# A three-stage attention loop: rope moved from GpSimd to VectorE, the gate folded into tanh, and four projections made of three fp32r passes

## The chip, the cores and the metric

The kernel runs on one core of one Trainium2 chip. The metric is the device time of one execution in microseconds (us). The profiled execution has a span and a time of its own beside the timed runs.

## The reference

Two layers over x of 4 batches x 256 positions x 256 features (T = 1024 tokens). Each layer is an attention and a feed-forward part, each behind a layer norm with a per-batch shift and scale, and added back with a gate. The change touches only the first layer's attention:

```
q, k, v = silu(x @ Wq), silu(x @ Wk), silu(x @ Wv);  z, a, b = x @ Wz, x @ Wa, x @ Wb
q, k, v = causal convolution over 4 positions, per feature           # 16 heads of 128 features
q, k    = q * cos + rot_half(q) * sin, the same for k;  q, k = q / |q|, k / |k|
for s in range(4):                                                   # key and value s positions back
    out += (dot(q, k_s) * scale * sigmoid(a_s * b)) * v_s
out = out * rsqrt(mean(out^2) over all heads) * norm_w * silu(z);  return out @ Wout
```

After it come a feed-forward with weights decoded from 4-bit indices, a softmax attention, and a mixture of experts.

## The kernel before, in words

Every engine has its own program; they meet at semaphores (`wait_ge`, `then_inc`). The first attention is a loop of 18 turns, one head a turn, written as `turn(h, hh, par, st)` on each engine. It is a software pipeline of three stages: turn h does stage 1 of head h (projections, silu, convolution, rope, squares), stage 2 of head h-1 (scores S, gate, A, turned v, output o) and stage 3 of head h-2 (the output turned feature-major and written to G). Turn 0 has stage 1 alone, turn 1 stages 1 and 2, turns 2 to 15 all three, turns 16 and 17 drain. Within a turn each engine executes its instructions strictly in the order written.

Tiles are 128 partitions x 1024 columns. Only the four lags 0 to 3 matter, so S is eight blocks of 128 x 128 near the diagonal and four strips of 3 columns (the seams), each multiplied by a band mask. PSUM holds slot(0) and slot(1) (1024 columns each; q and v go to slot 0, k, z and o to slot 1), the score blocks from bank 4 on, and bank 7 for the sums of squares. The order of one turn before:

- TensorE (PE): q (L530), transpose of the row sums (L536), transposes of sz for head h-2 (L542), k (L550) and v (L552), S (L561, L563), z token-major (L570), v turned (L577), sums of squares (L587), o (L597, L601). A projection is four fp32 matmuls of 512 columns (L515), which the trace shows as eight records.
- ScalarE (ACT): silu (L865) and first convolution tap (L875) of q; G for head h-2 (L885); silu and tap of k and of v; squares of q and k (L894); silu of z (L898); tanh of the gate (L900); v_tok (L908, 8 pieces); squares of o with their sums (L919, 8 pieces, in two halves, the second waiting for VectorE).
- VectorE (DVE): gate times mask (L1100, L1102); three taps each of q, k, v (L1086); A (L1118); the rope's sums (L1092); o times sz (L1136, 8 pieces).
- GpSimd (POOL): a times b (L1458 to L1466), one small power (L1473), the rope's two products for q and for k (L1479, L1482).
- SyncE (SP): the broadcast row of b, the two half swaps for the rope of q and of k, the weights of head h+2, and two fills for the mixture of experts.

`since(h, n)` is true in the loop's body and for h >= n. `by_halves` (L491) was there already for the second attention: it makes a product of three fp32r matmuls, lower weights by upper rows, upper by lower, upper by upper (L493 to L495).

## Time and profile before

| | |
|---|---|
| median of 3 runs | 1290.36 us (1282.28 to 1298.84) |
| profiled execution | time 1295.99 us, span 1294.2 us |
| busy in the span | PE 1116.0, DVE 840.9, ACT 535.9, POOL 493.1 us |
| first attention's turns | from about 51 to 517 us |

Busy time is a sum over instructions; an engine that waits is idle. L-numbers are lines of the kernel before. In rows of the timeline, `x8` merges eight instructions of one kind, and `[0.67 <-PE psum L515]` says that the engine had been idle for 0.67 us and what released it. PEclk is TensorE's granted clock as a share of full speed (1.00 is 2.4 GHz, 0.50 is 1.2 GHz).

### The profile page before, as it was taken

Reading aid. Unit: us, or ns where it says so; the run is one execution under the profiler, and the core shown is the slowest. Engines: PE = TensorE matmul, PEld = TensorE weight load, DVE = VectorE, ACT = ScalarE, POOL = GpSimd, SP = SyncE. Lnnn points to the kernel's source line nnn. Section 1 sums busy time; section 2 is a strip of 40 time slices with the busy share of each in tenths; the row PEclk is TensorE's granted clock in tenths of the full one; section 3 lists DMA queues with packets and bytes.
Section 4 is the critical chain, followed back from the end, with each engine's and each line's share of the span. In section 5 each row is a group of like instructions: output and inputs, shape, how many; then the busy total and the mean of one; then the engine's idle time right before and its main releaser. Section 6 shows DMA issues by size and latency. Waiting matters only on the chain.

```text
span 1294.2 us, 17161 instructions
## 1 busy us (share of the span) xinstructions
PE 1116.0 (86%) x5821; PEld 798.1 (62%) x5821; DVE 840.9 (65%) x1299; ACT 535.9 (41%) x1144; POOL 493.1 (38%) x274
## 2 busy tenths in 40 slices
PE   6979999999999996974995999999997976509996
PEld 4656666766666664432432899999996434208885
DVE  1499999999999994895114677788874013503344
ACT  1245566665566563990001555555552001103320
POOL 0167867888668773004001111111110000355661
PEclk8799999999999997997897999999998996859997
DMA  6144333343333331006000211111101000138854
GB/s 256 26 127 124 92 105 103 105 136 99 91 107 107 98 114 62 1 1 178 1 1 7 64 37 39 49 49 49 49 0 49 1 12 1 54 143 253 275 180 172
DMA packets 51349, 110.50 MB, mean 85 GB/s; under 512 B 7827, under 2 KB 30558, under 8 KB 50544
## 3 DMA queue, kind: packets, MB, share of 16 engines
q1 hardware_dynamic: 46704, 101.10, 25.5%
q0 software_dynamic: 4608, 8.94, 1.8%
q8 instruction: 20, 0.33, 0.1%
q14 instruction: 17, 0.14, 0.0%
HBM read 69.52 MB, written 27.89 MB: 75 GB/s over the span
## 4 chain that ended last, share of the span: by engine, by line
PE 49%; DVE 33%; issue 8%; ACT 5%; POOL 3%; DMA 1%; DVEq 1%; POOLq 0%; ACTq 0%; SPq 0%
DVE arena L1086 13%; PE psum L515 8%; PE psum L714 4%; PE psum L616 4%; PE psum L802 4%; DVE arena L1092 4%; PE psum L493 3%; PE psum L495 3%; PE psum L494 3%; PE psum L687 3%; DVE arena L1136 2%; PE psum L247 2%; PE psum L812 2%; POOL slot_rows L1520 2%; DVE arena L1183 2%
## 5 line engine op out<-in xcount | busy, mean ns | idle before, releaser
L1086 DVE SCALAR_TENSOR_TENSOR arena<-arena,par_in 128x1024 f32<-128x1024 f32 x144 | 273.4, 1899 | 31.5 <-ACT arena L875 18.6
L515 PE MATMUL psum<-h_t,arena 128*128 128x512 f32 x384 | 174.4, 605 | 0.0
L284 POOL TENSOR_TENSOR small<-small 128x8 f32<-128x8 f32 x6 | 9.9, 1643 | 325.4 <-DVE small L275 309.1
L515 PEld LDWEIGHTS psum<-h_t,arena 128*128 128x128 f32 x384 | 71.9, 194 | 82.1 <-issue 82.1
L616 PE MATMUL psum<-G,arena 128*128 128x512 f32 x256 | 112.1, 600 | 2.7 <-DVE G L1275 1.5
L1482 POOL TENSOR_TENSOR arena<-arena,cst 128x1024 f32<-128x1024 f32 x32 | 104.8, 3274 | 2.2 <-DMA arena<-arena 2.2
L1479 POOL TENSOR_TENSOR arena<-arena,cst 128x1024 f32<-128x1024 f32 x32 | 102.0, 3189 | 5.0 <-DVE arena L1086 5.0
L1497 POOL TENSOR_TENSOR arena_r<-arena,arena_r 128x512 fp32r<-128x512 f32 x16 | 21.2, 1325 | 217.0 <-ACT arena_r L969 217.0
L958 ACT ACTIVATE arena<-psum,small 128x256 f32<-128x256 f32 x128 | 59.2, 472 | 85.8 <-DVE small L1223 85.7
L919 ACT ACTIVATE arena<-psum,small 128x128 f32<-128x128 f32 x128 | 45.2, 366 | 105.4 <-PE psum L601 70.5
L616 PEld LDWEIGHTS psum<-G,arena 128*128 128x128 f32 x256 | 49.2, 193 | 64.2 <-issue 64.2
L1528 POOL DMA_INDIRECT out_rows<-arena x64 | 62.2, 972 | 46.7 <-DVE arena L1368 25.1
L493 PE MATMUL psum<-arena_r 128*128 128x256 f32 x256 | 77.8, 304 | 1.5 <-DVE arena_r L1248 1.5
L494 PE MATMUL psum<-arena_r 128*128 128x256 f32 x256 | 73.4, 287 | 0.0
L495 PE MATMUL psum<-arena_r 128*128 128x256 f32 x256 | 73.4, 287 | 0.0
L1092 DVE TENSOR_TENSOR arena<-arena 128x1024 f32<-128x1024 f32 x32 | 71.3, 2227 | 0.0
L865 ACT ACTIVATE arena<-psum 128x1024 f32<-128x1024 f32 x48 | 49.4, 1030 | 44.5 <-PE psum L515 44.5
L587 PE MATMUL psum<-arena,cst 128*16 128x128 f32 x512 | 58.9, 273 | 4.0 <-ACT arena L894 4.0
L714 PE MATMUL psum<-arena,h_t 128*128 128x128 f32 x512 | 62.2, 275 | 0.0
L1473 POOL TENSOR_TENSOR small<-small 128x16 f32<-128x16 f32 x16 | 61.1, 3818 | 2.6 <-DVE small L1110 2.6
L714 PEld LDWEIGHTS psum<-arena,h_t 128*128 128x128 f32 x512 | 60.7, 192 | 1.5 <-DVE arena_r L1241 0.2
L802 PE MATMUL psum<-arena 128*128 128x256 f32 x256 | 61.4, 383 | 0.0
(196 smaller groups left out, 2471.4 us busy)
## 6 DMA issues: line engine op xcount, KB each, us to landing
arena<-arena SPq DMA_DIRECT2D x64, 256.0 KB, 3.5
arena<-in_w_moe SPq DMA_DIRECT2D x32, 384.0 KB, 3.8
slot_rows<-nowhere SPq DMA_DIRECT2D x16, 576.0 KB, 5.6
arena<-slot_rows SPq DMA_DIRECT2D x32, 288.0 KB, 3.8
arena<-in_w_qkvz SPq DMA_DIRECT2D x16, 512.0 KB, 5.0
arena<-b_rows SPq DMA_DIRECT2D x16, 512.0 KB, 3.6
arena<-in_qkv_codes SPq DMA_DIRECT2D x16, 384.0 KB, 3.1
arena<-in_qkv_scales SPq DMA_DIRECT2D x64, 96.0 KB, 3.0
```

The costliest lines, as they stand in the source:

```text
L493: nc.tensor.matmul(dst, w_l, x_h, start=start, stop=False, skip_group_check=True)
L494: nc.tensor.matmul(dst, w_h, x_l, start=False, stop=False, skip_group_check=True)
L495: return nc.tensor.matmul(dst, w_h, x_h, start=False, stop=stop, skip_group_check=True)
L515: i = nc.tensor.matmul(dst[0:rows, n * 512:n * 512 + 512], w(k), h_t[:, k * T + n * 512:k * T + n * 512 + 512], start=(k == 0), stop=(k == ...
L616: i = nc.tensor.matmul(bank(2 * m + n), w[:, h * D + m * P:h * D + m * P + P], G[:, h * T + n * 512:h * T + n * 512 + 512], start=(h == 0) ...
L714: i = nc.tensor.matmul(slot(0)[:, t * P:t * P + P], h_t[:, k * T + t * P:k * T + t * P + P], w(2, k), start=(k == 0), stop=(k == KC - 1))
L802: i = nc.tensor.matmul(bank(2 + 2 * (e % 2) + j)[:, 0:CAP], we[e % WRING][:, k * D + j * P:k * D + j * P + P], xT[e % 2][:, k * CAP:(k + 1 ...
L1086: nc.vector.scalar_tensor_tensor(by_batch(dst), by_batch(u[s])[:, :, j:j + S], par_in[:, bass.ds(M_CW + (w * H + h) * TAPS + j, 1)], by_ba ...
L1092: nc.vector.tensor_tensor(rot[s], rot[s], sw[s], ALU.add).then_inc(sg("a0_rope_" + s), 1)
L1479: nc.gpsimd.tensor_tensor(by_batch(rot[s]), by_batch(c_[s]), over_tiles(cos_t, B), ALU.mult)\
L1482: nc.gpsimd.tensor_tensor(by_batch(sw[s]), by_batch(sw[s]), over_tiles(sin_t, B), ALU.mult)\
L1528: nc.gpsimd.indirect_dma_start(out_rows, bass.IndirectOffsetOnAxis(place.bitcast(I32)[:, c:c + 1], 0), eo[e % RING][:, r * D:(r + 1) * D], ...
```

## The change

- Rope: all six passes for q and k go to DVE. POOL keeps only the small power.
- Gate: tanh(a * b / 2) takes a as its scale, eight ACT pieces of 128 or 131 columns, straight from the broadcast b. The product on POOL is gone. The seams lie beside their blocks now (131 columns a block, WIDE), so the mask is one pass, and the four seam matmuls are gone.
- Projections: q, k, v and z by `by_halves`, twelve fp32r matmuls each. The rows are split once (ACT copies, DVE subtracts), the weights once a head: `upper0` on ACT, `lower0` on DVE. z is now feature-major like the others.
- Output: ACT squares o, then copies o times 1/|q| into `on` (8 pieces each). PE turns `on`, and DVE multiplies what it turned by norm_w and silu(z) into G.
- Order: on PE, S comes before v; v and z follow it. The expert index tables and W_out are loaded after the loop's last turns.

The core of the diff (PE, ACT, DVE; then what SP and POOL lose):

```diff
@@ tensor
-                    pe.wait_ge(sg(f"a0_w{par}"), 16 * (hh + 1))
+                    pe.wait_ge(sg("a0_w_lo"), h + 1)
                     ...
-                    project(slot(0), lambda k: w(0, k), P).then_inc(sg("a0_q"), 1)
+                    project0(slot(0), 0).then_inc(sg("a0_q"), 1)
                 if 3 in st:
-                    pe.wait_ge(sg("a0_g"), h - 1)
+                    pe.wait_ge(sg("a0_on"), h - 1)
                     pe.wait_ge(sg("a0_A"), h - 1)
                     for i in range(NT):
-                        t = nc.tensor.transpose(s_block(i), sz[par][:, i * P:i * P + P], ident)
+                        t = nc.tensor.transpose(g_block(i), on[:, i * P:i * P + P], ident)
                     t.then_inc(sg("a0_gT"), 1)
                 if 1 in st:
                     ...
-                        pe.wait_ge(sg("a0_g"), h - 1)
-                        pe.wait_ge(sg("a0_sqo"), h - 1)
-                    project(slot(1), lambda k: w(1, k), P).then_inc(sg("a0_k"), 1)
-                    pe.wait_ge(sg("a0_silu_q"), h + 1)
-                    project(slot(0), lambda k: w(2, k), P).then_inc(sg("a0_v"), 1)
+                        pe.wait_ge(sg("a0_on"), h - 1)
+                    project0(slot(1), 1).then_inc(sg("a0_k"), 1)
                 if 2 in st:
                     ...
                         pe.wait_ge(sg("a0_gT_sb"), h - 1)
                         pe.wait_ge(sg("a0_A"), h - 1)
                     for i in range(NT):
-                        nc.tensor.matmul(s_block(i), kr[...], qr[:, i * P:i * P + P], start=True, stop=True)
-                    for b in range(B):
-                        i = nc.tensor.matmul(s_seam(b), ...)
-                    i.then_inc(sg("a0_S"), 1)
+                        m = nc.tensor.matmul(s_block(i), kr[...], qr[:, i * P:i * P + WIDE], start=True, stop=True)
+                    m.then_inc(sg("a0_S"), 1)
+                if 1 in st:
+                    pe.wait_ge(sg("a0_silu_q"), h + 1)
+                    project0(slot(0), 2).then_inc(sg("a0_v"), 1)
                 if 1 in st:
                     pe.wait_ge(sg("a0_silu_k"), h + 1)
-                    for t in range(NT): ...
+                    project0(slot(1), 3).then_inc(sg("a0_z"), 1)
@@ scalar
+            def upper0(h, hh, par):
+                act.wait_ge(sg(f"a0_w{par}"), 16 * (hh + 1))
+                if since(h, 1):
+                    act.wait_ge(sg("a0_z"), h)
+                nc.scalar.activation(w_hi, wh[par], ACT.Copy).then_inc(sg("a0_w_hi"), 1)
-                if 3 in st:
-                    act.wait_ge(sg("a0_gT"), h - 1)
-                    nc.scalar.activation(G[:, bass.ds((h - 2) * T, T)], psum[...], ACT.Copy, scale=...)
                     ...
                     nc.scalar.activation(sz[par], slot(1), ACT.Silu).then_inc(sg("a0_silu_z"), 1)
-                    act.wait_ge(sg("a0_ab"), h + 1)
-                    nc.scalar.activation(gate, gate, ACT.Tanh, scale=0.5).then_inc(sg("a0_tanh"), 1)
+                if 4 in st:
+                    upper0(h + 1, hh + par, 1 - par)
                 if 2 in st:
                     ...                                   (v_tok, as before)
+                if 1 in st:
+                    act.wait_ge(sg("a0_b"), 16 * (h + 1))
+                    ...
+                    for i in range(NT):
+                        n = P if i % 2 else WIDE
+                        m = nc.scalar.activation(gate[:, i * WIDE:i * WIDE + n], b_all[:, i * P:i * P + n], ACT.Tanh,
+                                                 scale=a_tok[:, bass.ds(h * NT + i, 1)])
+                    m.then_inc(sg("a0_tanh"), 1)
+                if 2 in st:
                     act.wait_ge(sg("a0_o"), h)
                     ...
-                        if i == NT // 2:
-                            m.then_inc(sg("a0_sqo_lo"), 1)
-                            act.wait_ge(sg("a0_g_hi"), h)
                     ...                                   (8 squares of o, now into on)
                     m.then_inc(sg("a0_sqo"), 1)
+                    act.wait_ge(sg("a0_sqo"), h)
+                    for i in range(NT):
+                        c = slice(i * P, i * P + P)
+                        m = nc.scalar.activation(on[:, c], slot(1)[:, c], ACT.Copy, scale=rqk[1 - par][:, i:i + 1])
+                    m.then_inc(sg("a0_on"), 1)
@@ vector
+            def lower0(h, par):
+                dve.wait_ge(sg("a0_w_hi"), h + 1)
+                nc.vector.tensor_tensor(w_lo[par], wh[par], w_hi.bitcast(F32), ALU.subtract).then_inc(sg("a0_w_lo"), 1)
                 ...                                       (gate mask; conv q; ssq_s)
+                if 3 in st:
+                    dve.wait_ge(sg("a0_gT"), h - 1)
+                    nc.vector.scalar_tensor_tensor(G[:, bass.ds((h - 2) * T, T)], psum[:, 4 * 512:4 * 512 + T],
+                                                   par_in[:, bass.ds(M_NW + h - 2, 1)], sz[par], ALU.mult, ALU.mult)\
+                        .then_inc(sg("a0_gT_sb"), 1)
                 ...                                       (conv k; A, now two instructions)
-                    conv(2, "v", cv[par])
-                    rope("q")
+                    cos_part("q")
+                    cos_part("k")
+                    sin_part("q")                         (product and sum)
+                    conv(2, "v", cv[par])
                     ...                                   (row sums)
-                    for n in range(NT): ...               (8 pieces of o times sz)
-                    rope("k")
+                if 4 in st:
+                    lower0(h + 1, 1 - par)
+                if 1 in st:
+                    sin_part("k")
@@ sync
-                    sp.wait_ge(sg("a0_gm"), h)
-                sp.dma_start(gate[:, 0:T], b_rows[...]).then_inc(sg("a0_b"), 16)
+                    sp.wait_ge(sg("a0_tanh"), h)
+                sp.dma_start(b_all, b_rows[...]).then_inc(sg("a0_b"), 16)
                 ...
             sp.wait_ge(sg("a0_z"), H)
+            (the three loads of lut_idx, from the start of the program)
+            sp.wait_ge(sg("a0_gm"), H)
             sp.dma_start(wout, a["w_out"]).then_inc(sg("in_wout"), 16)
@@ gpsimd
-                    (a_head copy, seams and blocks of the gate; for q and k: rot = c * cos, sw = sw * sin)
```

## Rows read from the trace of the kernel before

**Rows 1.** Busy time by engine in a stretch of the turns.

```profile
200.00:300.00 100.00, 95.65 (x574) 66.62 (x573) 94.81 (x90) 58.97 (x134) 79.77 (x30) 1.00 0.37 107
```

Its columns: stretch, length; busy us of PE, PEld, DVE, ACT, POOL; PEclk, DMA share, GB/s.

**Rows 2.** Timeline of ACT: silu of q in turns 0, 1, 2, then the loop's end.

```profile
55.21 1.02 ACT L865 ACTIVATE arena<-psum 128x1024 f32<-128x1024 f32 x1 [4.49 <-PE psum L515]
...
85.04 1.02 ACT L865 ACTIVATE arena<-psum 128x1024 f32<-128x1024 f32 x1 [5.88 <-PE psum L515]
...
107.74 1.03 ACT L865 ACTIVATE arena<-psum 128x1024 f32<-128x1024 f32 x1
...
488.87 0.37 ACT L919 ACTIVATE arena<-psum,small 128x128 f32<-128x128 f32 x1 [4.34 <-PE psum L601]
...
515.48 1.11 ACT L885 ACTIVATE G<-psum,par_in 128x1024 f32<-128x1024 f32 x1 [0.95 <-PE psum L542]
```

**Rows 3.** Timeline of ACT through turn 5, in order.

```profile
191.04 1.15 ACT L875 ACTIVATE arena<-arena,par_in 128x1024 f32<-128x1024 f32 x1 [0.28 <-ACT arena L865]
...
197.29 1.02 ACT L865 ACTIVATE arena<-psum 128x1024 f32<-128x1024 f32 x1 [1.11 <-PE psum L515]
...
198.46 1.15 ACT L875 ACTIVATE arena<-arena,par_in 128x1024 f32<-128x1024 f32 x1
...
203.54 1.03 ACT L898 ACTIVATE arena<-psum 128x1024 f32<-128x1024 f32 x1 [0.39 <-PE psum L570]
...
205.42 2.16 ACT L908 ACTIVATE arena<-psum,small 128x128 f32<-128x128 f32 x8
...
211.93 0.37 ACT L919 ACTIVATE arena<-psum,small 128x128 f32<-128x128 f32 x1 [4.34 <-PE psum L601]
...
213.22 0.21 ACT L919 ACTIVATION_READ_ACCUMULATOR arena<-psum,small  x1
...
217.03 1.04 ACT L865 ACTIVATE arena<-psum 128x1024 f32<-128x1024 f32 x1
```

**Rows 4.** Timeline of DVE: taps of turn 5 and of turn 1.

```profile
192.37 1.28 DVE L1086 SCALAR_TENSOR_TENSOR arena<-arena,par_in 128x1024 f32<-128x1024 f32 x1 [0.69 <-ACT arena L875]
...
203.13 7.87 DVE L1086 SCALAR_TENSOR_TENSOR arena<-arena,par_in 128x1024 f32<-128x1024 f32 x3
```

```profile
81.79 3.91 DVE L1086 SCALAR_TENSOR_TENSOR arena<-arena,par_in 128x1024 f32<-128x1024 f32 x3
```

**Rows 5.** Groups by line: a DVE pass with a PSUM operand, second attention.

```profile
L1241 DVE SCALAR_TENSOR_TENSOR arena_r<-psum,par_in,arena_r 128x1024 fp32r<-128x1024 f32 x32 | 41.1, 1283 | 17.4 <-ACT arena_r L975 13.5 <-ACT arena_r L984 3.8
```

**Rows 6.** Timeline of PE in turns 5 and 6.

```profile
197.09 1.95 PE L561 MATMUL psum<-arena 128*128 128x128 f32 x16
...
204.31 3.67 PE L587 MATMUL psum<-arena,cst 128*16 128x128 f32 x32
...
216.62 1.09 PE L542 MATMUL psum<-cst,arena 128*128 128x128 f32 x8 [1.08 <-DVE arena L1136]
...
217.54 7.03 PE L515 MATMUL psum<-h_t,arena 128*128 128x512 f32 x16
```

**Rows 7.** Timeline of PE: fp32r matmuls of 512 columns, second attention.

```profile
858.92 0.39 PE L494 MATMUL psum<-lut_w_r,arena_r 128*128 128x512 f32 x1
...
859.15 0.39 PE L495 MATMUL psum<-lut_w_r,arena_r 128*128 128x512 f32 x1
```

**Rows 8.** TensorE's clock in two stretches without or with little work (columns as Rows 1).

```profile
69.00:70.00 1.00, 0.00 (x0) 0.00 (x0) 1.00 (x1) 0.00 (x0) 0.15 (x1) 1.00 0.00 0
79.00:80.00 1.00, 0.43 (x2) 0.44 (x3) 1.00 (x3) 0.17 (x1) 0.00 (x0) 0.79 0.00 0
```

**Rows 9.** Timeline of PE in turns 0 and 1, behind its two longest waits.

```profile
71.37 1.92 PE L587 MATMUL psum<-arena,cst 128*16 128x128 f32 x16 [4.00 <-ACT arena L894]
...
79.56 0.47 PE L536 MATMUL psum<-cst,arena 128*128 128x128 f32 x1 [2.64 <-DVE arena L1125]
...
79.83 8.61 PE L515 MATMUL psum<-h_t,arena 128*128 128x512 f32 x16
```

**Rows 10.** DMA issues by line: size and time to landing.

```profile
arena<-in_w_out SPq DMA_DIRECT2D x1, 2048.0 KB, 10.2
```

More of the change, by code:

```diff
@@ L20 @@
 PAD = TAPS - 1
-BAND = T + B * PAD
+WIDE = P + PAD
+BAND = NT * WIDE
 INTER, LUT = 688, 16
@@ L113, in build @@
         ident, ones, inv_d = cst[:, C_ID:C_ID + P], cst[:, C_ONE:C_ONE + P], cst[:, C_INV:C_INV + P]
-        strict, mask, seam = cst[:, C_STRICT:C_STRICT + P], cst[:, C_MASK:C_MASK + P], cst[:, C_SEAM:C_SEAM + PAD]
+        strict = cst[:, C_STRICT:C_STRICT + P]
+        band = cst[:, C_MASK:C_MASK + WIDE]
         cos_t, sin_t = cst[:, C_COS:C_COS + S], cst[:, C_SIN:C_SIN + S]
@@ L325, in slot, with s_block, g_block @@
             return psum[:, i * T:i * T + T]
-        def s_block(i):
+        def s_block(i, n=WIDE):
+            o = (4 + i // 3) * 512 + (i % 3) * WIDE
+            return psum[:, o:o + n]
+        def g_block(i):
             return psum[:, 4 * 512 + i * P:4 * 512 + i * P + P]
-        def s_seam(b):
-            return psum[:, 4 * 512 + T + b * PAD:4 * 512 + T + b * PAD + PAD]
         def turns0(eng, turn):
-            turn(0, 0, 0, (1,))
-            turn(1, 0, 1, (1, 2))
-            with eng.Fori(1, H // 2) as i:
-                turn(2 * i, i, 0, (1, 2, 3))
-                turn(2 * i + 1, i, 1, (1, 2, 3))
+            turn(0, 0, 0, (1, 4))
+            turn(1, 0, 1, (1, 2, 4))
+            with eng.Fori(1, H // 2 - 1) as i:
+                turn(2 * i, i, 0, (1, 2, 3, 4))
+                turn(2 * i + 1, i, 1, (1, 2, 3, 4))
+            turn(H - 2, H // 2 - 1, 0, (1, 2, 3, 4))
+            turn(H - 1, H // 2 - 1, 1, (1, 2, 3))
             turn(H, H // 2, 0, (2, 3))
@@ L734, in turn1 @@
                     m.then_inc(sg("a1_o"), 1)
-            pe.wait_ge(sg("in_lo"), KC)
+            pe.wait_ge(sg("in_lo"), 2 * KC)
             turns1(pe, turn1)
@@ L910, in turn @@
                     m.then_inc(sg("a0_v_tok"), 1)
+                if 1 in st:
+                    act.wait_ge(sg("a0_b"), 16 * (h + 1))
+                    if since(h, 1):
+                        act.wait_ge(sg("a0_gm"), h)
+                    for i in range(NT):
[4 more added lines that the diff above has]
+                if 2 in st:
                     act.wait_ge(sg("a0_o"), h)
                     if since(h, 2):
-                        act.wait_ge(sg("a0_sqo"), h - 1)
+                        act.wait_ge(sg("a0_gT"), h - 1)
                     for i in range(NT):
-                        if i == NT // 2:
-                            m.then_inc(sg("a0_sqo_lo"), 1)
-                            act.wait_ge(sg("a0_g_hi"), h)
-                        m = nc.scalar.activation(junk[:, i * P:i * P + P], slot(1)[:, i * P:i * P + P], ACT.Square, scale=rqk[1 - par][:, i:i + 1],
+                        c = slice(i * P, i * P + P)
+                        m = nc.scalar.activation(on[:, c], slot(1)[:, c], ACT.Square, scale=rqk[1 - par][:, i:i + 1],
                                                  accum_out=ss_all[:, bass.ds((h - 1) * NT + i, 1)])
                     m.then_inc(sg("a0_sqo"), 1)
+                    act.wait_ge(sg("a0_sqo"), h)
+                    for i in range(NT):
+                        c = slice(i * P, i * P + P)
+                        m = nc.scalar.activation(on[:, c], slot(1)[:, c], ACT.Copy, scale=rqk[1 - par][:, i:i + 1])
+                    m.then_inc(sg("a0_on"), 1)
+            for k in range(KC):
+                act.wait_ge(*norm("n0", "out", k))
+                nc.scalar.activation(chunk(hh_h, k), chunk(h_t, k), ACT.Copy).then_inc(sg("in_hi"), 1)
+            upper0(0, 0, 0)
             turns0(act, turn)
```

142 lines of the change are left out of this document (60 added, 82 removed), and 4 rows, old and new, of the table REUSED.

## The prediction

> **What bounds the kernel now.** I read the busy times by stretch first. In the turns PE and DVE are both busy 95% of the time, POOL 80%, ACT 59% [rows 1]. That looks like two bounds, and both are softer than they seem. DVE's share is inflated by POOL: three taps take 3.91 us when POOL is quiet and 7.87 us while POOL runs the rope [rows 4], so DVE's real work is far below its busy time. So the share cannot tell what the change is worth; the order of the waits can. I therefore took the timeline of ACT through one turn [rows 3]. ACT begins head h with silu of q directly after the last square of o of head h-1, with no idle time (217.03), although it is idle 4.34 us earlier for PE's o. One loop of waits therefore already passes through ACT: silu of q, ..., o, squares of o, silu of the next q. From the o of turn 5 (211.93) to that of turn 15 (488.87) [rows 2, 3] it is 276.9 us, 27.7 us a turn. The new kernel keeps this loop and rearranges what lies on it, so I follow that loop link by link, then ask whether an engine's sum of work is longer.
>
> **What is relieved.** On PE a projection is eight records in half of 7.03 us [rows 6], 3.5 us. By halves it is twelve matmuls 0.23 us apart [rows 7]: 2.8 us. Each saves 0.7 us, and the four seam matmuls vanish. PE's sum becomes 4 x 2.8 + S 1.8 + turned o 1.1 + turned v 1.0 + sums of squares 3.6 + o 4.0 + 0.1 = 22.8 us. DVE gets nine taps at 3.9 for three, ten passes of some 1.25 (mask, G, A, six of rope, lower weights) [rows 4, 5] and 0.4 of small ones: 24.6 us. Both are under 27.7, and POOL's 80% falls away with the stretched taps. If sums of work set the pace, this is a gain; that is the first rival.
>
> **What the loop costs.** I start at silu of q of turn h, at 0.
> - Silu to tap is 1.17 us (197.29 to 198.46) [rows 3]; tap start to DVE's first tap is 1.33 (191.04 to 192.37) [rows 3, 4]. DVE starts its taps of q at 2.5.
> - The three taps of q, then the small clamp: 3.9. 6.4.
> - New on the path: DVE multiplies turned o of head h-2 into G, one pass with a PSUM operand, 1.28 [rows 5] plus 0.05 to hand over: 7.75. Before, ACT did this right behind its tap of q, ahead of DVE's taps. The turned o itself is ready at 1.1, since PE turns `on` as soon as ACT has it.
> - PE may start S only then, because S overwrites the banks that G is read from. S is 16 records, 1.95 us with the tail of the last [rows 6], 1.8 to the start of what follows. 9.6. PE had ended k at 3.9 and sat idle for 3.8 us.
> - New on the path: v now stands behind S. 2.8, and 0.2 to ACT: 12.6. Before, silu of v started 197.29 - 189.72 = 7.6 us after silu of q (189.72 being one turn, 27.31, before 217.03) [rows 3]. Its delay is 5.0 us.
> - ACT in order: silu, 1.17 to the tap, then five starts 1.0 apart (square, square, silu of z, upper0, v_tok; from 203.54 to 205.42 lie two such passes, and the taps take 1.15), then v_tok's 2.16 [rows 3]. Sum 8.3, of which 0.95 is upper0, new on the path: 20.9. PE would be ready for o at about 19.8 (z, turned v, sums of squares behind v), so o waits for ACT.
> - o: 0.1 and 4.0. Squares of o start at 25.0. Tanh, 8 pieces like v_tok, 2.2, ends at 23.1 and is hidden in ACT's wait for o; if a piece took 0.5 us rather than 0.27 it would cost nothing still.
> - Squares of o: four pieces take 1.5 us (211.93 to 213.43) [rows 3], eight 2.9 with the accumulator's last read. New: the wait for the squares and eight copies like v_tok, 2.2. `on` is ready at 30.1, and only then ACT turns to silu of the next q, which PE finished at 28.
>
> So a turn takes **30.1 us against 27.7**. DVE (24.6) and PE (22.8) have slack in it: DVE's rope of k ends some 5 us before the next taps of q, and rope's swaps land while the taps of k run. SP's queue gains no transfer in a turn: b waits for tanh rather than the mask, and its landing has ten us before its use.
>
> **The ends.** Start: before PE's first q the rows and the weights must be split. Three passes on ACT (2.9) and one more on DVE (1.3) come in, 0.3 of it beside PE's turning of a, and q takes 0.7 less: +3.2 us on the 55.21 of the first silu [rows 2]. Turn 0 took 29.8 us (55.21 to 85.04) with the rope stretched by POOL [rows 2]. Now DVE's chain is: taps q, k, v 11.6, cosines 2.4, sine and sum 2.5, lower0 1.3, then q, silu and tap again, 23.1, and 1.6 for the slow clock that this spot has (below): -5.1. Turn 1 took 22.7 [rows 2] and by the same links without G is 25.0: +2.3. From silu of q in turn 2 to the squares of o in turn 15 it was 381.1 us [rows 2]; it becomes 13 x 30.1 plus 24.1 (no upper0 in the last) = 415.4: +34.3. The drain from there to G's last pass was 27.7 (488.87 to 516.59) [rows 2]. Now it is squares and copies 5.1, turn 1.2, G 1.3, S 1.8, turned v 1.2, v_tok 2.2, o 4.1, squares and copies 5.1, turn 1.2, G 1.3 = 24.5, and 5 at half clock as before: +1.8. The index tables and W_out, moved behind the turns, start with z of turn 15; W_out takes 10.2 us to land [rows 10], the tables as long, and the drain is 29 us, so they are hidden; exposed they would cost up to 10. Everything behind is unchanged. Sum at full clock: 3.2 - 5.1 + 2.3 + 34.3 + 1.8 = **+36.5 us**.
>
> **TensorE's clock.** Before, PE never idles long in the steady turns and the clock stays at 1.00 [rows 1]. Now it would idle twice a turn, about 2.3 us (waiting for `on`) and 3.8 us (waiting for G), with only turned o and k between. The rows allow both answers: in the 4.00 us of idleness that end at 71.37 the clock stayed 1.00, while at the end of the 2.64 before 79.56 it fell [rows 8, 9]. The 16 records that followed that fall took 8.61 rather than 7.03 us [rows 6, 9]: 1.6 us a fall. It hits S and v, both on the path; a fall in the first gap only slows turned o and k, which have 3.8 us to spare. Bounds: 0, and 3.2 a turn (two falls that count). I take a fall in every second turn, 14 x 0.5 x 1.6 = 11 us, since the rows stand one for one. The Trainium skill speaks against the change here: "TensorE: Matmul & The Clock Gate", section "HAM oscillation — how this bites in real kernels", tells of a loop in which a wait for data in each iteration re-throttled the array each iteration. By that rule all 14 turns would pay; that is the third rival, and this trace supports it only half.
>
> The profiled execution's own time is 1295.99 us, so it becomes 1296.0 + 36.5 + 11 = 1343.5, a ratio of 1.0366. The median of the runs shown lies 5.6 us lower; by the ratio the forecast is **1338 us**.
>
> **The rivals.**
> 1. The sums of work decide: DVE 24.6 a turn and some 1.5 us of waiting for the tap behind lower0, q and silu, 26.1. 13 x -1.6 = -21, the start and turn 0 -2, turn 1 and the drain about 0: -23, or 1267 us; without the waiting 1247. For it: POOL's contention is large and goes [rows 4]. Against it: ACT's order closes the loop through o already today. It needs v or G off the path, and I see no way for that.
> 2. The loop as worked out, but the clock holds: 1296 + 36.5, or 1327. For it: the idleness at 69 us. Its lower end, should my handovers be 0.6 us a turn too dear, is 1318.
> 3. The clock falls in every turn, once (+22) or twice (+45): 1349 to 1372.
> 4. The change relieves but loses the gain exactly: upper0 and the copies hide, because PE and not ACT comes last before o. Then the turn is 28 to 29 and the time 1300 to 1315. It decides if ACT's pieces run faster than their rows; unlikely.
>
> **How the numbers follow.** Forecast (falls in some turns, 1330 to 1348) 0.40; rival 2 0.20; rival 3 0.20; rival 4 0.10; rival 1 0.10, half of it faster than 2%. Two per cent, 1264.6 and 1316.2 us, is about what a measurement of this kernel tells from no change. Rival 4, a tenth of rival 2 and half of rival 1 fall within it, 0.17; rival 1's lower half is faster, 0.05; the rest slower, 0.78. The range leaves out rival 1, the lower half of rival 4 and the upper third of rival 3: 1306 to 1364.
>
> **What would show it.** A turn of about 30 us between silus of q. ACT: silu of v 12.6 us after silu of q; no idle time before silu of q; an idle 1 to 2 us before the squares of o, released by PE. PE: idle 3 to 4 us before S, released by DVE's pass into G, and before the turned o, released by ACT's copies. DVE near 80% busy with taps at 1.2 us; POOL almost idle. PEclk below 1.00 in the turns. Wrong would be: DVE without idle time (rival 1), o waiting for the sums of squares (rival 4), or a wait for weights, b or index tables that I held to be covered.

## The result, and the profile after

| | before | changed |
|---|---|---|
| median | 1287.9 us (4 runs, 1282.28 to 1298.84) | 1358.7 us (4 runs, 1353.82 to 1359.47) |
| ratio | | 1.0531 (95% interval 1.0455 to 1.0607): slower |
| profiled execution: span | 1294.2 us | 1357.7 us |
| busy PE, DVE, ACT, POOL | 1116.0, 840.9, 535.9, 493.1 us | 1098.4, 802.4, 588.4, 211.1 us |

PE, DVE and POOL are all busy for less time than before, and the kernel is 5% slower. (The ratio is taken over all the runs; the two medians alone would give 1.055.) The forecast was 1338 us (1306 to 1364).

L-numbers in this part are those of the kernel that the row is from. In the changed kernel L877 is silu and L887 the tap behind it, L1123 the three other taps, L1154 the new pass into G, L554 the turning of `on`, L570 S, L500 to L502 the three passes of a projection, L867 `upper0`, L1113 `lower0`, L936 the squares of o, L942 the copies into `on`.

Busy time in two stretches of the turns, changed kernel (columns as in [rows 1]):

```profile
200.00:300.00 100.00, 79.59 (x428) 62.70 (x426) 72.85 (x70) 62.28 (x163) 8.70 (x3) 0.90 0.32 94
300.00:400.00 100.00, 80.55 (x436) 63.33 (x435) 73.10 (x69) 61.81 (x166) 8.70 (x3) 0.91 0.32 94
```

Against [rows 1], PE fell from 95.65 to 79.59, DVE from 94.81 to 72.85, and the clock from 1.00 to 0.90. No engine is full: an order of waits sets the pace. The group of the taps in the page shows what did get better:

```profile
L1123 DVE SCALAR_TENSOR_TENSOR arena<-arena,par_in 128x1024 f32<-128x1024 f32 x144 | 184.8, 1284 | 116.4 <-ACT arena L887 104.1
```

A tap takes 1284 ns on average, where three took 7.87 us beside POOL's products in [rows 4]. But DVE is idle 116.4 us before its taps, nearly all of it for ACT.

One turn of the loop, from the timeline of all engines in the changed kernel. The reader is to go down the rows and see who released whom:

```profile
237.44 0.37 ACT L936 ACTIVATE arena<-psum,small 128x128 f32<-128x128 f32 x1 [1.77 <-PE psum L606]
...
240.37 2.18 ACT L942 ACTIVATE arena<-psum,small 128x128 f32<-128x128 f32 x8
242.39 1.08 ACT L877 ACTIVATE arena<-psum 128x1024 f32<-128x1024 f32 x1
...
242.60 1.09 PE L554 MATMUL psum<-cst,arena 128*128 128x128 f32 x8 [2.20 <-ACT arena L942]
...
245.07 4.14 DVE L1123 SCALAR_TENSOR_TENSOR arena<-arena,par_in 128x1024 f32<-128x1024 f32 x3 [7.20 <-ACT arena L887]
...
249.22 1.28 DVE L1154 SCALAR_TENSOR_TENSOR G<-psum,par_in,arena 128x1024 f32 x1
...
250.75 3.83 PE L570 MATMUL psum<-arena 128*128 128x131 f32 x16 [4.25 <-DVE G L1154]
...
258.10 1.03 ACT L877 ACTIVATE arena<-psum 128x1024 f32<-128x1024 f32 x1 [9.23 <-PE psum L502]
...
263.22 1.05 ACT L867 ACTIVATE arena_r<-arena 128x1024 fp32r<-128x1024 f32 x1
264.16 2.17 ACT L917 ACTIVATE arena<-psum,small 128x128 f32<-128x128 f32 x8
...
266.16 2.49 ACT L927 ACTIVATE arena<-arena,small 128x131 f32<-128x131 f32 x8
```

Silu of q starts at 242.39 directly behind the copies, with no idle time in its row, though PE had ended q at 240.3. Its tap releases DVE, DVE's three taps and the pass into G release S at 250.75, v follows S, and ACT stands idle 9.23 us until v is there at 258.10: 15.7 us after silu of q, where it was 7.6 before. In [rows 3] the idle time before silu of v was 1.11 us.

The same as totals, in the view of waits over the turns from 112 to 525 us (engine, line and what it waited for: us in total, times, longest):

```profile
ACT arena L877 <- PE psum L502: 125.9, 26, 9.2
DVE arena L1123 <- ACT arena L887: 85.3, 14, 7.6
...
PE psum L570 <- DVE G L1154: 40.7, 13, 4.3
...
PE psum L554 <- ACT arena L942: 27.0, 13, 2.2
...
ACT arena L936 <- PE psum L606: 22.9, 13, 1.8
```

Each of PE, DVE and ACT waits for another in every turn. That is what a closed loop of waits looks like: nobody is full.

Where the 63.5 us of span are, by ACT's starts of silu of q (turns 0, 1, 2 and 15 of the changed kernel):

```profile
62.67 1.03 ACT L877 ACTIVATE arena<-psum 128x1024 f32<-128x1024 f32 x1 [6.58 <-PE psum L502]
...
88.15 1.03 ACT L877 ACTIVATE arena<-psum 128x1024 f32<-128x1024 f32 x1 [10.18 <-PE psum L502]
...
112.96 1.08 ACT L877 ACTIVATE arena<-psum 128x1024 f32<-128x1024 f32 x1
...
525.21 1.08 ACT L877 ACTIVATE arena<-psum 128x1024 f32<-128x1024 f32 x1
```

| stretch | before | changed | difference | forecast |
|---|---|---|---|---|
| to the first silu of q | 55.21 | 62.67 | +7.5 | +3.2 |
| turn 0 | 21.8 | 25.5 | +3.7 | -5.1 |
| turn 1 | 30.8 | 24.8 | -6.0 | +2.3 |
| silu q of turn 2 to squares of o of turn 15 (548.95) | 381.1 | 436.0 | +54.9 | +34.3 and 11 for the clock |
| from there to G's last pass | 27.7 | 30.4 | +2.7 | +1.8 |

The second row of [rows 2], at 85.04, is silu of k of turn 1 and not silu of q, as that heading and the prediction have it. In the kernel before, silu of q of turn 1 is this row of ACT's timeline, and silu of k comes only after the transpose of the row sums at 79.56 [rows 9]:

```profile
76.96 1.03 ACT L865 ACTIVATE arena<-psum 128x1024 f32<-128x1024 f32 x1 [3.77 <-PE psum L515]
```

So the two turns took 21.8 and 30.8 us before, not 29.8 and 22.7. The sum of the two is the same, and the sum of the forecast does not suffer: -2.8 for both together, measured -2.2.

The differences sum to 62.8; 0.7 us are left for all that stands behind the attention. Thirteen turns from 112.96 to 525.21 are 31.71 us each. They are not alike: the first eight take 31.8 to 33.0 us, the next four 30.4 to 30.5, the last 31.3. In S one sees why (timeline of PE, one row each of turns 5, 6 and 10 of the changed kernel):

```profile
218.92 3.44 PE L570 MATMUL psum<-arena 128*128 128x131 f32 x16 [2.71 <-DVE G L1154]
...
250.75 3.83 PE L570 MATMUL psum<-arena 128*128 128x131 f32 x16 [4.25 <-DVE G L1154]
...
380.43 2.04 PE L570 MATMUL psum<-arena 128*128 128x131 f32 x16 [2.79 <-DVE G L1154]
```

S takes 3.4 to 3.8 us in 9 of these 13 turns and 2.04 in the other four. The windows of the turn at 242.39 show the clock itself (columns as in [rows 8]):

```profile
243.00:247.00 4.00, 3.50 (x19) 2.60 (x17) 1.78 (x2) 2.08 (x3) 0.00 (x0) 1.00 0.00 0
247.00:251.00 4.00, 0.25 (x1) 0.28 (x2) 3.85 (x5) 1.71 (x2) 1.54 (x1) 0.77 0.15 34
251.00:255.00 4.00, 4.00 (x18) 3.91 (x19) 3.63 (x4) 0.00 (x0) 1.36 (x1) 0.50 0.37 97
```

1.00 while k runs, a fall during the idle time before S, then half speed (1.2 GHz) for all of S and the begin of v.

### The profile page after: what moved, and what is told of

It reads as the page before. It is cut to its first block, busy times and chain, and to the rows that moved or that the text cites. A ratio compares the mean times of both kernels' runs of the same rounds, so it can differ in the third digit from the quotient of the medians.

```text
span 1357.7 us, 16763 instructions
## 1 busy us (share of the span) xinstructions
PE 1098.4 (81%) x5565; PEld 827.9 (61%) x5565; DVE 802.4 (59%) x1269; ACT 588.4 (43%) x1386; POOL 211.1 (16%) x164
## 3 DMA queue, kind: packets, MB, share of 16 engines
q1 hardware_dynamic: 46704, 101.10, 24.6%
## 4 chain that ended last, share of the span: by engine, by line
PE 62%; DVE 16%; ACT 9%; issue 7%; POOL 3%; DMA 1%; ACTq 0%; DVEq 0%; POOLq 0%; SPq 0%
PE psum L500 6%; PE psum L502 6%; PE psum L501 6%; PE psum L720 4%; PE psum L622 4%; PE psum L592 4%; PE psum L808 4%; PE psum L570 4%; PE psum L522 3%; PE psum L602 3%; ACT arena L936 3%; DVE arena L1123 3%; PE psum L693 2%; ACT arena L942 2%; PE psum L251 2%
## 5 line engine op out<-in xcount | busy, mean ns | idle before, releaser
L1123 DVE SCALAR_TENSOR_TENSOR arena<-arena,par_in 128x1024 f32<-128x1024 f32 x144 | 184.8, 1284 | 116.4 <-ACT arena L887 104.1
L500 PE MATMUL psum<-lut_w_r,arena_r 128*128 128x512 f32 x384 | 166.6, 434 | 22.5 <-DVE arena_r L1113 12.4
L501 PE MATMUL psum<-lut_w_r,arena_r 128*128 128x512 f32 x384 | 159.2, 415 | 0.0
L502 PE MATMUL psum<-lut_w_r,arena_r 128*128 128x512 f32 x384 | 158.2, 412 | 0.0
L1496 POOL TENSOR_TENSOR small<-small 128x16 f32<-128x16 f32 x16 | 47.4, 2961 | 468.2 <-DVE small L1151 448.5
L877 ACT ACTIVATE arena<-psum 128x1024 f32<-128x1024 f32 x48 | 50.0, 1042 | 155.3 <-PE psum L502 155.3
L500 PEld LDWEIGHTS psum<-lut_w_r,arena_r 128*128 128x128 f32 x384 | 78.7, 205 | 43.0 <-issue 18.8
L502 PEld LDWEIGHTS psum<-lut_w_r,arena_r 128*128 128x128 f32 x384 | 77.2, 201 | 19.2
L501 PEld LDWEIGHTS psum<-lut_w_r,arena_r 128*128 128x128 f32 x384 | 78.5, 204 | 15.2
L570 PE MATMUL psum<-arena 128*128 128x131 f32 x256 | 48.8, 366 | 44.3 <-DVE G L1154 44.3
L500 PE MATMUL psum<-arena_r 128*128 128x256 f32 x256 | 77.6, 303 | 1.5 <-DVE arena_r L1290 1.5
L570 PEld LDWEIGHTS psum<-arena 128*128 128x128 f32 x256 | 45.7, 273 | 50.5 <-issue 50.4
L502 PE MATMUL psum<-arena_r 128*128 128x256 f32 x256 | 73.2, 286 | 0.0
```

The lines of the kernel that those rows point to most:

```text
L500: nc.tensor.matmul(dst, w_l, x_h, start=start, stop=False, skip_group_check=True)
L501: nc.tensor.matmul(dst, w_h, x_l, start=False, stop=False, skip_group_check=True)
L502: return nc.tensor.matmul(dst, w_h, x_h, start=False, stop=stop, skip_group_check=True)
L570: m = nc.tensor.matmul(s_block(i), kr[:, i * P:i * P + P], qr[:, i * P:i * P + WIDE], start=True, stop=True)
L877: nc.scalar.activation(by_batch(u[s])[:, :, PAD:PAD + S], by_batch(slot({"q": 0, "k": 1, "v": 0}[s])), ACT.Silu).then_inc(sg("a0_silu_" + ...
L1123: nc.vector.scalar_tensor_tensor(by_batch(dst), by_batch(u[s])[:, :, j:j + S], par_in[:, bass.ds(M_CW + (w * H + h) * TAPS + j, 1)], by_ba ...
```

## The experiments

All edits are on top of the changed kernel. Kernels that ran together share a chip and its runs of the kernel before (median 1294.88 us for the first four, 1291.68 for the next four, 1295.79 for the last three), so across groups the ratios are compared, beside the changed kernel's 1.0531. "Turn" is the mean over the 13 steady turns of the profiled execution.

| run | median us | ratio to before (95%) | turn |
|---|---|---|---|
| v ahead of S | 1302.41 | 1.0062 (1.0038 to 1.0085) | 27.54 |
| G pass ahead of the taps | 1287.25 | 0.9931 (0.9902 to 0.9960) | 26.44 |
| copies ahead of squares | 1341.66 | 1.0352 (1.0311 to 1.0394) | 30.70 |
| PE kept busy | 1337.60 | 1.0352 (1.0320 to 1.0384) | 30.41 |
| copies made twice | 1387.56 | 1.0733 (1.0663 to 1.0803) | 33.37 |
| cosine products twice | 1368.20 | 1.0579 (1.0522 to 1.0636) | 31.90 |
| plain fp32 projections | 1355.81 | 1.0478 (1.0417 to 1.0540) | 31.82 |
| G and copies first, lower rows early | 1248.29 | 0.9648 (0.9593 to 0.9703) | 24.33 |
| rope's products on POOL | 1376.92 | 1.0613 (1.0562 to 1.0665) | 32.40 |
| the best order, products on POOL | 1293.99 | 0.9987 (0.9966 to 1.0009) | 27.03 |
| the best order, plain fp32 | 1255.04 | 0.9678 (0.9631 to 0.9725) | 25.03 |

### v ahead of S

The same instructions on PE, two lines moved:

```diff
                     project0(slot(1), 1).then_inc(sg("a0_k"), 1)
+                if 1 in st:
+                    pe.wait_ge(sg("a0_silu_q"), h + 1)
+                    project0(slot(0), 2).then_inc(sg("a0_v"), 1)
                 if 2 in st:
                     ...                                   (S)
-                if 1 in st:
-                    pe.wait_ge(sg("a0_silu_q"), h + 1)
-                    project0(slot(0), 2).then_inc(sg("a0_v"), 1)
```

> PE does v before S again, one move of two lines. My theory (the loop silu q, taps q, G, S, v, silu v, ..., o, squares, copies, next silu q sets the turn, which is 31.7 us now) expects silu of v at 7 instead of 12.6 to 15.7 us after silu of q, PE's idle time before S down from 4.3 to about 1.5 us, a turn of 27 us (S, z, turned v, sums of squares, o behind G) and a time of about 1295 us. The rival that the turn is set by the sum of work on an engine (no instruction is added or removed) or by the fp32r passes expects the time unchanged, 1350 to 1360.

1302.41 us, 4.5% below the changed kernel by the ratios, with no instruction less. ACT and PE in one turn:

```profile
332.37 1.08 ACT L877 ACTIVATE arena<-psum 128x1024 f32<-128x1024 f32 x1
...
339.31 1.02 ACT L877 ACTIVATE arena<-psum 128x1024 f32<-128x1024 f32 x1 [0.47 <-PE psum L502]
```

```profile
340.74 2.04 PE L573 MATMUL psum<-arena 128*128 128x131 f32 x16 [1.46 <-DVE G L1154]
```

Silu of v starts 6.9 us after silu of q rather than 15.7, S waits 1.46 rather than 4.25 us, and the next silu of q comes at 359.12. The place of v alone is worth 4.2 us a turn.

### The G pass ahead of the taps of q

On DVE the block of L1154 moves ahead of the taps of q. It needs only the turned o, which PE has 1.1 us after `on`:

```diff
+                if 3 in st:
+                    dve.wait_ge(sg("a0_gT"), h - 1)
+                    nc.vector.scalar_tensor_tensor(G[:, bass.ds((h - 2) * T, T)], psum[:, 4 * 512:4 * 512 + T], ...)
                 ...                                       (taps and clamp of q)
-                if 3 in st:
-                    dve.wait_ge(sg("a0_gT"), h - 1)
-                    nc.vector.scalar_tensor_tensor(G[:, bass.ds((h - 2) * T, T)], psum[:, 4 * 512:4 * 512 + T], ...)
```

> DVE writes G (turned o times norm_w times silu z) before the taps of q instead of behind them. My theory expects S to start right behind k, 4 us after silu of q instead of 8.4, o to wait for ACT's v_tok only, and a turn of 26 to 27 us; time about 1290 us. DVE is then near its own sum of 24.6 us, so a little idle time before the taps of q remains. The rival (sums of work, or the order on DVE does not matter because DVE idles 7 us anyway before the taps) expects no change, 1350 to 1360.

1287.25 us; the whole loss is gone, again with no instruction less. DVE and PE, around silu of q at 352.62:

```profile
354.12 1.28 DVE L1147 SCALAR_TENSOR_TENSOR G<-psum,par_in,arena 128x1024 f32 x1 [1.45 <-PE psum L554]
355.32 1.27 DVE L1123 SCALAR_TENSOR_TENSOR arena<-arena,par_in 128x1024 f32<-128x1024 f32 x1
```

```profile
356.56 1.96 PE L570 MATMUL psum<-arena 128*128 128x131 f32 x16
```

The taps start 2.70 us after silu of q, where it was 2.68, so they lose nothing, and S starts 3.9 us after silu of q, right behind k and without idle time, rather than 8.4. The two runs together refute the first rival of the prediction as a reading of the changed kernel: its sums of work are the same in both.

### The copies ahead of the squares

ACT copies o into `on` straight from PSUM; the squares are taken from `on` one turn later, between the tap of k and silu of v:

```diff
+                if 3 in st:
+                    act.wait_ge(sg("a0_gT"), h - 1)
+                    for i in range(NT):
+                        m = nc.scalar.activation(on[:, c], on[:, c], ACT.Square, accum_out=ss_all[...])
                 ...
-                    for i in range(NT):
-                        m = nc.scalar.activation(on[:, c], slot(1)[:, c], ACT.Square, scale=rqk[1 - par][:, i:i + 1],
-                                                 accum_out=ss_all[...])
                     ...                                   (the eight copies)
```

> ACT copies o into its normalised form first, and takes the squares from that copy in the next turn, between the tap of k and silu of v, where ACT is idle 6 us or more. The same work, but 2.9 us of squares leave the loop. My theory expects 2.9 us a turn less, 14 turns: 41 us, about 1318; silu of q starts 2.3 us behind o instead of 5.1, and there PE's q (2.8 behind o) may become the later one, which would limit the gain to 2.2 us a turn, 1328. The rival that ACT's sum of work matters expects no change; that PE's work or DVE's sets the turn also expects none.

1341.66 us: a gain of 1.7% by the ratios, smaller than expected (1318 to 1328 us). ACT in one turn, then PE's S:

```profile
294.23 2.18 ACT L946 ACTIVATE arena<-psum,small 128x128 f32<-128x128 f32 x8 [1.67 <-PE psum L606]
...
297.31 1.03 ACT L877 ACTIVATE arena<-psum 128x1024 f32<-128x1024 f32 x1 [0.90 <-PE psum L502]
```

```profile
305.62 3.83 PE L570 MATMUL psum<-arena 128*128 128x131 f32 x16 [4.65 <-DVE G L1158]
```

The squares left the path (2.9 us), but two things gave most of it back. Silu of q now waits 0.90 us for PE's q, which was the next late thing. And PE waits 4.65 us before S, S takes 3.83 in every turn, and the clock of the stretch 300 to 400 is 0.88.

### PE kept busy

In PE's two idle stretches, fp32 matmuls of 256 columns into a bank that nobody reads, four ahead of the turned o and eight behind k:

```diff
+                if 3 in st and 1 in st:
+                    pe.wait_ge(sg("a0_A"), h - 1)
+                    for n in range(4):
+                        nc.tensor.matmul(bank(6, 256), ident, h_t[:, 0:256], start=True, stop=True)
                 ...                                       (turned o, k)
+                if 3 in st and 1 in st:
+                    for n in range(8):
+                        nc.tensor.matmul(bank(6, 256), ident, h_t[:, 0:256], start=True, stop=True)
```

> Twelve fp32 matmuls of 256 columns that nobody reads (0.43 us each at full clock) fill PE's two idle stretches in each turn: four before the turned o, eight behind k, up to S. They delay nothing that is on the loop as long as they fit, and keep PE busy. The clock term of my theory expects the granted clock at 1.00 through the turns, S in 1.9 us instead of 3.8, and 1.6 to 2.6 us a turn less: 1323 to 1337 us. If the clock costs nothing on the loop the time stays; if PE's sum of work sets the turn, 5 us of more work a turn make it 70 us longer.

1337.6 us. The filling is work for nothing, and the kernel is 1.7% (ratios) faster for it. PE's S, and the stretch 300 to 400:

```profile
329.87 2.04 PE L577 MATMUL psum<-arena 128*128 128x131 f32 x16 [0.80 <-DVE G L1161]
```

```profile
300.00:400.00 100.00, 93.02 (x535) 74.26 (x534) 78.19 (x75) 63.12 (x155) 9.65 (x4) 1.00 0.33 97
```

Clock 1.00, S 2.04 in place of 3.4 to 3.8, and a turn of 30.41 us, just what the four undisturbed turns of the changed kernel took. So the clock's share of the turn is 31.71 - 30.41 = 1.3 us. PE is 93% busy here, which by itself says nothing of a bound.

### The copies made twice

The eight copies into `on` are made a second time, behind a wait for the first eight. If they lie on the loop, the turn grows by what they take.

> ACT's eight copies of o into its normalised form are made twice, 2.2 us more ACT work behind the squares (and 0.1 for the wait between). My theory has them on the loop, also in the drain: 16 x 2.3 = 37 us longer than the changed kernel, about 1396 us. ACT is the engine with most idle time but one, so by the rival in which sums of work set the turn nothing happens (1359).

1387.56 us; by the ratios the second copies cost 1.9%, some 26 us, where 37 were expected. The turn went from 31.71 to 33.37, +1.7. Like turns show the full price: of the seven turns whose S ran at full clock, six took 32.6 to 32.7 us (the last of the 13 took 31.8), against 30.4 to 30.5 in the changed kernel, +2.2, just what the copies take. The mean grows by less because S fell to half clock in 6 of the 13 turns here, and in 9 there. The copies are on the path.

### The cosine products twice

DVE makes both cosine products a second time: 2.4 us and the waits, some 2.7 us more work a turn on an engine that is 73% busy.

> DVE makes both cosine products of the rope twice, 2 x 1.3 = 2.7 us more DVE work a turn (with the waits between). My theory has DVE idle some 7 us before the taps of q and the cosines off the loop: no change, at most 5 us, 1359 to 1364. The rival that DVE, with six rope passes more, sets the turn expects 16 x 2.7 = 43 us, 1402.

1368.2 us, 0.5% more by the ratios, and the intervals overlap. The steady turn is 31.90 against 31.71, and even that 0.2 is the clock: the turns without a fall took 30.4 to 30.5 us in both. So 2.7 us of work on DVE cost nothing there. The rest is in turns 0 and 1, where silu of q of turn 2 starts at 119.70 rather than 112.96; there DVE's work is the pace, as the prediction's chain for turn 0 had it. In the steady turn DVE only idles less ahead of its taps of q, 58.2 / 12 = 4.9 us on average (3.35 in the row below), where the changed kernel had 85.3 / 14 = 6.1:

```profile
313.37 4.14 DVE L1123 SCALAR_TENSOR_TENSOR arena<-arena,par_in 128x1024 f32<-128x1024 f32 x3 [3.35 <-ACT arena L887]
```

### Plain fp32 projections in the changed order

`by_halves` is undone for the loop: four fp32 matmuls of 512 columns each, and neither `upper0` nor `lower0` in it.

```diff
-                            i = by_halves(dst[:, n * 512:n * 512 + 512], w_hi[:, w], w_lo[par][:, w], hh_h[:, c], hh_l[:, c],
-                                          k == 0, k == KC - 1)
+                            i = nc.tensor.matmul(dst[:, n * 512:n * 512 + 512], wh[par][:, w], h_t[:, c],
+                                                 start=(k == 0), stop=(k == KC - 1))
```

> The four projections are four plain fp32 matmuls again (3.5 instead of 2.8 us each); upper0 and lower0 are gone in the loop (the first weights' upper copy and the split of the rows at the start remain). PE gets 2.8 us more work a turn, ACT and DVE one pass less each. On the loop: v +0.7, upper0 -0.95; PE comes 1.4 later before o than it did and then holds it up by 0.3. My theory expects the same time within 10 us, 1350 to 1369, and fewer falls of the clock may pull it lower. The rival in which PE's sum sets the turn, so that three passes are worth their saved time, expects 45 us longer, about 1400.

1355.81 us; its interval overlaps that of the changed kernel. What the three passes save at v (0.7 us), `upper0` takes back on ACT (0.95 us). In the changed order they bring nothing measurable; in turns without a fall of the clock it is 30.4 to 30.5 us with them and 30.6 to 30.7 without.

### Both repairs of the order, and the lower rows early

The G pass first, the copies ahead of the squares, and `lower0` of the next head moved ahead of DVE's taps of v, so that PE's next q doesn't wait for it.

```diff
                 ...                                       (rope)
+                if 4 in st:
+                    lower0(h + 1, 1 - par)
+                if 1 in st:
                     ...                                   (taps of v, row sums)
-                if 4 in st:
-                    lower0(h + 1, 1 - par)
```

> G before the taps of q (e2), copies first and squares a turn later (e3), and lower0 on DVE ahead of the taps of v, so that the next q does not wait for it. By the loop the turn would be 23.5 us; DVE's own 24.6 to 25.5 then sets it. Against e2 (26.4 a turn) that is 1 to 2 us a turn less: 1260 to 1275 us, and DVE's idle time before its taps near zero. If the loop through ACT were still what sets e2, the gain would be 2.9 a turn, 1247. If e2 is set by PE (22.8 and its waits), nothing is gained, 1287.

1248.29 us, 3.5% faster than the kernel before and 8.4% faster than the changed one. DVE through the begin of a turn (silu of q at 301.56), then the stretch 300 to 400:

```profile
304.31 1.28 DVE L1151 SCALAR_TENSOR_TENSOR G<-psum,par_in,arena 128x1024 f32 x1
305.50 1.27 DVE L1127 SCALAR_TENSOR_TENSOR arena<-arena,par_in 128x1024 f32<-128x1024 f32 x1
```

```profile
300.00:400.00 100.00, 93.64 (x566) 74.01 (x565) 95.52 (x92) 78.50 (x205) 15.33 (x4) 1.00 0.41 118
```

DVE's rows follow each other without a bracket of idle time but 0.15 us between dependent taps. The turn is 24.33 us, and the prediction's sum of DVE's work was 24.6. Here the first rival comes true as far as these rows tell: once the order is mended, DVE's sum of work decides. No run changes DVE's work alone in this order. With DVE at 95.52 it has little left to give.

### The rope's products back on POOL, in both orders

The cosine and sine products of q and k go back to GpSimd, once in the changed kernel and once in the mended one.

> The changed kernel with one part undone: POOL makes the rope's four products again, DVE only the two sums (that of q behind the taps of v, as before). My theory has DVE with 7 us of idle time in the changed kernel's turn, which POOL's contention (taps of 7.9 instead of 4.1 us while POOL works) eats, but the loop through ACT only meets DVE at the taps of q, while POOL is then idle or nearly so: the same time within 10 us in the steady turns, and up to 10 us longer in turns 0 and 1, where DVE sets the pace; 1355 to 1372. If moving the rope was worth DVE's relief by itself, undoing it costs 14 x 3 or more: over 1400.

> The same undone in the reordered kernel of e8, whose turn of 24.4 us is DVE's own work. There the contention should count: DVE loses 4.8 us of products a turn and gains the stretching of its taps by POOL's 13 us; the kernel before had 25.7 us of DVE busy in a turn with such a mix. My theory expects a turn of 26 to 28 us, 1270 to 1300 us. If the place of the rope is worth nothing here either, 1248.

In the changed kernel: 1376.92 us, a turn of 32.40 rather than 31.71, and silu of q of turn 2 at 122.50 rather than 112.96. In the mended one: 1293.99 us, a turn of 27.03 rather than 24.33. Taps of v beside POOL's products and taps of q without them, from the timeline of DVE in the first of the two:

```profile
302.12 7.96 DVE L1123 SCALAR_TENSOR_TENSOR arena<-arena,par_in 128x1024 f32<-128x1024 f32 x3 [3.59 <-ACT arena L887]
...
319.48 4.14 DVE L1123 SCALAR_TENSOR_TENSOR arena<-arena,par_in 128x1024 f32<-128x1024 f32 x3 [4.65 <-ACT arena L887]
```

The contention of [rows 4] is there again, 7.96 against 4.14. But in the changed order it costs the steady turn nothing: these turns alternate between 31.8 and 33.0 us, and so do the first eight of the changed kernel (32.4 on average in both). The 0.7 us between the means are the clock's, since S fell in all 13 turns here and in 9 there; the intervals of the two kernels overlap. The rope's place counts only in turns 0 and 1, which take 60.4 rather than 50.3 us.

In the mended order it is worth 2.7 us a turn, 3.5% of the kernel. Not all of that is DVE's work: the turns there swing between 23.4 and 34.0 us, DVE is not full, and the clock is below 1.00:

```profile
200.00:300.00 100.00, 91.46 (x529) 72.07 (x528) 88.32 (x67) 72.65 (x192) 57.00 (x20) 0.94 0.40 115
```

How the 2.7 us divide between the slower DVE and the falls of the clock that its lateness brings is open. That is where the expected gain went: it was real, and in the changed order DVE spent it idling.

### Plain fp32 projections in the mended order

The order of the mended kernel (G pass and copies first) with the projections of the kernel before.

> The reordered kernel of e8 with plain fp32 projections (upper0 and lower0 gone from the loop). PE's work becomes 22.8 + 2.8 = 25.6 us a turn, DVE's 23.2. My theory, in which e8 is set by sums of work, expects PE to set the turn: 25.7 to 26.5 us, 18 to 30 us longer, 1266 to 1278. If three passes are worth nothing here, as in e7, 1248, or less by DVE's saved pass (1231).

1255.04 us, better than expected; the interval overlaps the mended kernel's. The stretch 300 to 400:

```profile
300.00:400.00 100.00, 100.00 (x485) 60.27 (x485) 89.32 (x85) 72.83 (x197) 15.54 (x4) 1.00 0.41 118
```

PE is the bound, at 100.00, and a turn takes 25.03 us. So three passes are worth 0.7 us a turn at best; nearly all of the gain over the kernel before needs the rope off POOL and the mended order together, since the mended order with the products on POOL stands at 0.9987. What the gate in tanh and the new output passes are worth by themselves no run shows.

## Why the prediction was right, and what was off

- **The kernel before.** The prediction sees a loop of waits through ACT closed "already today" and takes the old turn of 27.7 us for that loop's. The trace does not bear that out. The chain that ended last, from 150 to 260 us of the kernel before, is two thirds DVE's:

```profile
by line: DVE arena L1086 41.1%; PE psum L515 12.5%; DVE arena L1092 12.3%; issue 9.3%; DVE arena L1136 7.6%; DVE arena L1118 4.5%; ACT arena L875 4.2%; PE psum L542 4.0%; ACT arena L865 3.8%; DVEq L1086 1.5%; DVE arena L1125 0.7%; DVE small
```

  It runs from o times sz through PE's k and silu of k to DVE's taps, A, the stretched taps of v and the rope's sum. So the old turn was set by DVE's work beside POOL's, which the change does relieve; the loop through ACT is what the new order made longer than that. The forecast of the new turn did not rest on this reading, since its links were added up by themselves.
- **The loop.** "a turn takes **30.1 us against 27.7**" at full clock: the turns without a fall took 30.4 to 30.5, and 30.41 with PE kept busy. The links are those of the trace: silu of q without idle time, S released by DVE's pass into G, v behind S, turned o released by the copies, an idle 1.77 us before the squares of o. DVE was 73% busy rather than near 80. Off by 0.3 us: the taps start 2.68 rather than 2.5 us after silu of q, three taps take 4.14 with 0.15 us between each two where 3.9 was taken from turn 1, and S takes 2.04.
- **The two new links.** Shown one at a time: v behind S costs 4.2 us a turn, G behind the taps 5.3, each with the clock that it spoils. Either alone brings back most of the loss, since both stand in one chain, taps, G, S, v.
- **The clock.** The step "I take a fall in every second turn, 14 x 0.5 x 1.6 = 11 us" was too small. S ran at half clock in 9 of 13 turns, and the turns' excess over 30.45 us sums to 412.25 - 395.85 = 16.4 us, 1.3 a turn or 1.8 a slow S. The measured 1358.7 us lies within the stated range, but outside the 1330 to 1348 of the forecast's own case and inside the 1349 to 1372 of the third rival, a fall in every turn. The turns are between the two: eight in a row had a fall, then four had none. By the Trainium skill ("TensorE: Matmul & The Clock Gate", section "HAM oscillation — how this bites in real kernels") a loop whose matmuls waited for data in each iteration lost the clock in each; this trace agrees in 9 of 13 turns. The filling matmuls confirm the cause. Why it spares four turns stays open: their idle time before S, 2.6 to 2.8 us, is like that of the odd turns before them (2.7), whose S was slow.
- **The start.** "+3.2" became +7.5. 2.5 of it lies in a part from which the change only took the three loads of the index tables: ACT's copy of b and a starts at 52.23 rather than 49.71. That start moves between 47.4 and 53.1 us over the eleven experiments, whose code up to there is one and the same, so 2.5 us say nothing of the change; their cause stays open. From that copy to the first silu it was 10.4 rather than 5.5 us, +4.9. 1.9 of it is a cost that the prediction had seen as relief ("q takes 0.7 less"): while the rows and weights are split, PE idles, the clock falls (0.50 from 55 to 61 us), and most of the first q runs at it, 4.7 us for what takes 2.8:

```profile
57.94 0.77 PE L500 MATMUL psum<-lut_w_r,arena_r 128*128 128x512 f32 x1 [3.97 <-DVE arena_r L1113]
58.50 0.63 PE L501 MATMUL psum<-lut_w_r,arena_r 128*128 128x512 f32 x1
```

- **The sum.** The profiled execution was forecast at 1343.5 us and took 1359.47. Of the missing 16.0 the clock makes 5.4, the handovers 13 x 0.35 = 4.5, the start 4.3, turn 0 0.8, the drain 0.9 and what stands behind the attention 0.7; turn 1 and turn 15 took 0.6 less than forecast. For the medians some 5 us more come from scaling: the profiled execution of before lay 5.6 us above its median, that of the changed kernel only 0.8.
- **Luck.** The terms "-5.1" for turn 0 and "+2.3" for turn 1 have the wrong sign, +3.7 and -6.0, because the row at 85.04 was taken for silu of q. They were made as differences against one and the same wrong border, so their sum came out right. As times of the new kernel the two, 24.7 and 25.0 us, were good: 25.5 and 24.8.
- **What was held to be covered** was: W_out and the index tables start at 550.75 and 540.63, and nothing in the drain waits for them; weights and b are on no list of waits. Tanh's eight pieces (2.49 us) lie in ACT's wait for o.
- **Rivals.** Sums of work: refuted for this order (two moves without a change of work gain 4.5 and 5.7%, 2.7 us more work on DVE cost nothing in like turns), right for the mended one as far as rows tell. The clock holds: refuted. It hides: refuted for the copies by the doubled ones, +2.2 in like turns. "I see no way for that", on v or G off the path, was true of the kernel as written, and one moved block was enough to make it false.

## What to carry to other kernels

Before judging an edit by the work it removes, look for the loop of waits that its order closes, also through an engine that isn't full, and write the links down with their times. In a software pipeline a pass that frees a buffer goes ahead of work that nobody on the loop waits for, and a projection that feeds the longest chain goes ahead of one that is blocked by a wait. A move that only changes the order is the first experiment to make: here a single one was worth 4.5 or 5.7%, where the rope's place in the mended order is worth 3.5%. And compare like turns: a mean over turns with and without a fall of the clock put 0.7 us on the rope's place that belong to the clock.

## What the runs showed of the hardware that was not expected

- The clock did not answer alike to like idle times: in the turn at 210.56 it fell at the turned o, behind 2.2 us of idle time (0.60 from 211 to 214 us), and again before S; in the next it held there (1.00 from 243 to 247) and fell in the 4.25 us before S. With plain fp32 projections PE idled 3.6 us before S in all but the last of the 13 turns, and S ran at full clock in six of them and slower in seven. Twelve filling matmuls a turn kept it at 1.00 and gained 1.7%.
- DVE passes that read PSUM (1.28 us for 1024 columns) take as long as those from SBUF (1.27 to 1.29 us). In the loop's turns a DVE pass that depends on the one just before it starts 0.15 us late, and three taps take 4.14 us; in turn 1, whose code stands outside the loop, the same three took 3.91 [rows 4].
- ACT's eight copies of 128 columns with a scale take 2.18 us, eight squares with their accumulator reads 2.9.
- The part ahead of the first attention varies by 5.7 us between executions of one and the same code: 47.4 and 47.7 us where the mean clock of the first 47 us was 0.78, 51.8 to 53.1 where it was 0.71 to 0.73. Starts of single profiled executions should not be compared to closer than that.
